# Graph attention, 8192 nodes: the adjacency fetched in 3 MB pieces from a layout with partitions outside

**Profiler page.** One profiled execution on the slowest core, in us unless ns is written; L12 is line 12 of the kernel. 1 busy time (PEld: TensorE's weight loads), 2 busy tenths in 40 slices (PEclk: granted clock), 3 DMA queues, 4 the chain that ended last, 5 costly groups with the idle time before them and its releaser, 6 DMA issues.

```text
span 787.6 us, 16460 instructions
## 1 busy us (share of the span) xinstructions
PE 355.8 (45%) x6364; PEld 310.3 (39%) x6364; DVE 422.0 (54%) x1730; ACT 609.8 (77%) x543; POOL 426.3 (54%) x403
## 2 busy tenths in 40 slices
PE   5941323527262543536262443727263453654342
PEld 5931213516161433526161442626152342553242
DVE  4583335282543728274553729264462757645785
ACT  2895676887888888797988879796989888779543
POOL 1010567557372856647373856737373777545670
PEclk9955555756565575757566565656556575675657
DMA  8999999999999999999999999999999999999310
GB/s 346 428 378 430 420 405 407 406 420 406 419 406 414 413 408 413 408 418 406 415 412 406 413 406 414 408 413 408 408 412 408 416 402 401 415 391 333 118 42 23
DMA packets 36016, 299.58 MB, mean 380 GB/s; under 512 B 9434, under 2 KB 11498, under 8 KB 18912
## 3 DMA queue, kind: packets, MB, share of 16 engines
q1 hardware_dynamic: 20448, 272.90, 84.4%
q0 software_dynamic: 12896, 21.54, 8.0%
q10 hardware_dynamic: 2592, 4.06, 1.4%
HBM read 298.32 MB, written 8.45 MB: 390 GB/s over the span
## 4 chain that ended last, share of the span: by engine, by line
DMA 52%; ACT 20%; DVE 12%; issue 9%; PE 6%; ACTq 0%; DVEq 0%
DMA adj_ring<-adj_t 52%; ACT mask_ring L435 15%; PE psum L1115 2%; PE psum L1084 1%; ACT L444 1%; PE psum L1069 1%; ACT agg L445 1%; DVE left L614 1%; ACT y_out L461 1%; DVE word L612 1%; DVE word L617 1%; DVE stats L803 1%; ACT expd L444 1%; ACT x_turn L473 1%; DVE res L798 1%
## 5 line engine op out<-in xcount | busy, mean ns | idle before, releaser
L435 ACT ACTIVATE mask_ring<-adj_ring,half 128x2048 bf16<-128x2048 int32 x256 | 498.6, 2000 | 121.0 <-DMA adj_ring<-adj_t 114.1
L407 POOL DMA_INDIRECT vals<-table,nbr_i x320 | 356.4, 1114 | 252.5 <-DVE nbr_i L666 126.1
L1084 PE MATMUL psum<-pack,mask_ring 128*128 128x8 bf16 x4096 | 147.5, 168 | 360.6 <-ACT mask_ring L435 360.2
L1084 PEld LDWEIGHTS psum<-pack,mask_ring 128*128 128x128 bf16 x4096 | 130.8, 103 | 398.8 <-ACT mask_ring L435 392.6
L612 DVE MAX8 word<-psum 128x8 f32<-128x512 f32 x64 | 44.4, 693 | 318.3 <-PE psum L1084 318.1
L1115 PE MATMUL psum<-vals,ident 128*128 128x129 f32 x640 | 114.6, 340 | 12.2 <-ACT agg L445 8.1
L1115 PEld LDWEIGHTS psum<-vals,ident 128*128 128x128 f32 x640 | 102.0, 245 | 12.6 <-issue 8.2
L413 POOL DMA_INDIRECT vals<-table,over_i x64 | 64.1, 1002 | 41.8 <-DVE over_i L746 20.9
L766 DVE TENSOR_TENSOR vals<-vals,wgt 128x2580 f32<-128x2580 f32 (+2 forms) x20 | 46.3, 2317 | 0.7
L617 DVE MAX8 word<-left 128x8 f32<-128x512 f32 x64 | 44.5, 695 | 2.2
L614 DVE MATCH_REPLACE8 left<-word,psum 128x512 f32<-128x512 f32 x64 | 43.6, 681 | 0.0
(11 more groups left out here) (132 smaller groups left out, 464.3 us busy)
## 6 DMA issues: line engine op xcount, KB each, us to landing
adj_ring<-adj_t SPq DMA_DIRECT2D x127, 2048.0 KB, 18.3
vals<-table,nbr_i POOLq DMA_INDIRECT x320, 7.0
table<-vals POOLq DMA_DIRECT2D x4, 1040.0 KB, 21.6
x_all<-x SPq DMA_DIRECT2D x8, 512.0 KB, 6.5
out<-y_out ACTq DMA_DIRECT2D x13, 256.0 KB, 11.3
adj_ring<-adj_t SPq DMA_DIRECT2D x2, 1024.0 KB, 10.4
vals<-table,over_i POOLq DMA_INDIRECT x64, 6.8
out<-y_out ACTq DMA_DIRECT2D x5, 128.0 KB, 1.8
```

The lines of the kernel that those rows point to most:

```text
L407: nc.gpsimd.indirect_dma_start(out=found[:, k, t, s, :], out_offset=None, in_=table, in_offset=bass.IndirectOffsetOnAxis(ap=nbr_i[:, k, t, ...
L435: nc.scalar.activation(mask_ring[:, n % RM].rearrange("p q i -> p (q i)"), adj_ring[:, m % RA, n % DS * CJ:(n % DS + 1) * CJ].rearrange("p ...
L1084: op = nc.tensor.matmul(psum[:, it % 4, at:at + WJ], mask_ring[:, n % RM, q, :], pack[:, :], start=False, stop=True, skip_group_check=True)
```

**Starting point.**

- median of three runs: 792.76 us (792.44 to 793.77)
- profiled execution, its own time: 789.61 us
- its span: 787.6 us
- ScalarE busy: 609.8 us (77%)
- VectorE, GpSimd, TensorE busy: 422.0, 426.3, 355.8 us
- DMA moved: 299.58 MB, mean 380 GB/s
- adjacency on the chain that ended last: 52% of the span

**Computes.**

```python
Wh  = x @ W                                   # x: 8192 x 128
e   = leaky_relu(Wh @ a[:128] + (Wh @ a[128:]).T, 0.2)
att = softmax(where(adj > 0, e, -9e15), axis=1)   # adj: 8192 x 8192 int32, about 4 ones in a row
out = layernorm(x + elu(att @ Wh))
```

**Modification.** The host lays the adjacency out with the partition outermost: each partition's 2 MB lie together, tile after tile, and a row has 2176 elements (8.7 KB) of padding behind it. A fetch takes three chunks (3 MB, 24 KB from each partition's row) into a ring of three slots; a piece may span two tiles. The last four chunks come as pieces of two, one and one. A fetch into a slot waits until all chunks of the piece that was in it are masked. The ring grows from 64 to 72 KB a partition; to make room, `agg` and `expd` share memory with the startup buffer `x_turn`, and `spread` lies in the part of `vals` behind `found`.

```diff
-    DS = CH // DC
-    RA = 4
+    SC = 3
+    RA = 3
...
+    NC = NT * CH
+    pieces = [(k, SC) for k in range(0, NC - 4, SC)] + [(NC - 4, 2), (NC - 2, 1), (NC - 1, 1)]
+    piece_of = [m for m, (first, some) in enumerate(pieces) for _ in range(some)]
...
-        adj_ring = sb("adj_ring", [P, RA, DJ, P], I32)
+        adj_ring = sb("adj_ring", [P, RA, SC * CJ, P], I32)
...
-        x_turn = sb("x_turn", [P, 4, WF * P])
+        parts = sb("parts", [P, 2, 2, TG, F])
+        x_turn = parts.rearrange("p a b t f -> p (a b t f)")[:, 0:4 * WF * P].rearrange("p (k n) -> p k n", k=4)
+        agg, expd = parts[:, 0], parts[:, 1]
...
+        spread = vals.rearrange("p t f -> p (t f)")[:, GB:GB + 2 * TG * P].rearrange("p (b t i) -> p b t i", b=2, t=TG)
...
-            for m in range(NT * DC):
-                slot = m % RA
+            for m, (first, some) in enumerate(pieces):
                 if m >= RA:
-                    sp.wait_ge(s_mask, DS * (m - RA + 1))
-                if m < NT * DC - 1:
-                    sp.dma_start(adj_ring[:, slot].rearrange("p q i -> p (q i)"), adj_t[m]).then_inc(s_adj[slot], 16)
-                else:
...
+                    sp.wait_ge(s_mask, pieces[m - RA + 1][0])
+                sp.dma_start(adj_ring[:, m % RA, 0:some * CJ].rearrange("p q i -> p (q i)"),
+                             adj_t[:, first * CJ * P:(first + some) * CJ * P]).then_inc(s_adj[m % RA], 16)
...
             def sign(n):
-                m = n // DS
...
+                m = piece_of[n]
+                q = (n - pieces[m][0]) * CJ
+                act.wait_ge(s_adj[m % RA], m // RA * 16 + 16)
                 if n >= RM:
                     act.wait_ge(s_pack, n - RM + 1)
                 nc.scalar.activation(mask_ring[:, n % RM].rearrange("p q i -> p (q i)"),
-                                     adj_ring[:, m % RA, n % DS * CJ:(n % DS + 1) * CJ].rearrange("p q i -> p (q i)"),
+                                     adj_ring[:, m % RA, q:q + CJ].rearrange("p q i -> p (q i)"),
                                      ACT.Sign, bias=half[:, :]).then_inc(s_mask, 1)
...
-    adj_t = adj.reshape(128, tiles, 128, chunks, tiles // chunks).transpose(1, 3, 2, 4, 0)
+    adj_t = np.zeros((128, tiles * 8192 + 2176), np.int32)
+    adj_t[:, 0:tiles * 8192] = adj.reshape(128, tiles, 128, tiles).transpose(2, 1, 3, 0).reshape(128, -1)
```

More of the change, by code:

```diff
@@ L144, in gat_norm @@
         over_w = sb("over_w", [P, TG])
-        spread = sb("spread", [P, 2, TG, P])
         wgt = sb("wgt", [P, TG, ND])
@@ L158, in gat_norm @@
         rden = sb("rden", [P, 2, TG, 1])
-        agg = sb("agg", [P, 2, TG, F])
-        expd = sb("expd", [P, 2, TG, F])
         res = sb("res", [P, 2, TG, F])
@@ L242, in gat_norm @@
         s_ylast = sem("s_ylast")
-        s_adj_last = sem("s_adj_last")
         s_out = [sem(f"s_out{k}") for k in range(2)]
@@ L357, in _ @@
                         with sp.Fori(0, DC) as c:
-                            sp.dma_start(adj_ring[:, 0].rearrange("p q i -> p (q i)"),
-                                         adj_t[bass.ds(g * DC + c, 1)].rearrange("o p n -> (o p) n")
-                                         ).then_inc(c_adj, 16)
+                            sp.dma_start(adj_ring[:, 0, 0:DJ].rearrange("p q i -> p (q i)"),
+                                         adj_t[:, bass.ds((g * DC + c) * DJ * P, DJ * P)]).then_inc(c_adj, 16)
                             sp.wait_ge(c_seen, (g * 2 + sweep) * DC + c + 1)
@@ L1203 @@
     w = np.ascontiguousarray(L0_gnn_W)
-    tiles, chunks = 64, 2
-    adj_t = adj.reshape(128, tiles, 128, chunks, tiles // chunks).transpose(1, 3, 2, 4, 0)
+    tiles = 64
+    adj_t = np.zeros((128, tiles * 8192 + 2176), np.int32)
+    adj_t[:, 0:tiles * 8192] = adj.reshape(128, tiles, 128, tiles).transpose(2, 1, 3, 0).reshape(128, -1)
     arrays = {
-        "adj_t": np.ascontiguousarray(adj_t).reshape(tiles * chunks, 128, -1),
+        "adj_t": adj_t,
         "x_t": np.ascontiguousarray(x.reshape(128, tiles, 128).transpose(2, 1, 0)).reshape(128, -1),
```

**Effect.** Slower: a run takes 1.4% more time than it did.

The kernel became slower: 804.12 us against 793.12 us for the kernel before on the same chip, ratio 1.0136 (95% interval 1.0116 to 1.0156). One of the four executions of the kernel after ran in a slow state and took 1049.38 us; it counts in the median of 804.12 us but not in the ratio, and without it the median is 803.50 us (803.41 to 804.75). The profiled execution took 803.41 us, its span 801.4 us, 13.8 us longer than the span before. The profiled execution of the kernel before took 789.61 us, 3.5 us less than its median, so a few us between the two profiles prove nothing.

The account below looks back on a forecast made before the run. Transfers were taken to bound the kernel up to 700 us, compute the end. 792.8 - 3.4 (larger requests) - 1.3 (head start) + 1.3 (landings) gave about 789.4 us; predicted 789.5, range 780 to 803.

Parts of the forecast that it names:

- What bounds the kernel: Whole kernel: transfers bind it from 20 to 700 us at 400 to 430 GB/s; behind 720 us the end hangs on compute.
- Larger requests make the stream 0.5% faster: Adjacency stream: 24 KB a partition instead of 16 KB, a third fewer requests, saves 0.5% of 680 us, 3.4 us.
- The head start of the ninth chunk: At the start: 1 MB more in the ring, 2.5 us at 411 GB/s, about half showing; 1.3 us saved.
- Slots freed after three masks: Ring: a slot frees after 6.0 us instead of 4.0; about 15 us still queued, enough except where ScalarE is held up long.
- landings of three chunks: Tail: three chunks arriving at once cost about half a chunk, 1.3 us.
- shared buffers: agg, expd and spread placed on older buffers: no added wait.
- strided rows: Adjacency reads, within the slower case: perhaps slower than one contiguous block, so row sums come late; no size of its own.
- the late gathers: Gathers sharing engines with the stream may land late and stall ScalarE, 1 to 2 us in each of some 13 batches.
- the way to the other side: Strongest slower case: late gathers or slow strided rows empty the ring, about 808 us; slower by over 0.2% had chance 0.31.

**Why the prediction was wrong.**

The main cause: fetching the adjacency with 24 KB a partition makes the gathers of the neighbour rows land late (10.4 us in the median instead of 7.0, 13.7 instead of 6.8 for the far neighbours, up to 30.72 us in the tail). In the tail the batches follow each other closely. VectorE stands 14.95 and 2.18 us for the rows of one batch of two tiles, the reciprocals of the batch ahead of it come late, and ScalarE waits 17.76 us for them instead of 3.19. The masks stand still behind that, the ring stays full, and the DMA engines idle (share 0.30 from 700 to 720 us, 0.96 before). With the layout, the ring and its releases kept and only the tail's fetches cut into halves of 12 KB a partition, the kernel took 791.49 us instead of 803.50 (804.12 with all four executions), ratio 0.9994 (0.9975 to 1.0012) to the kernel before.

- *What bounds the kernel.* It was said that the stream bounds it up to 700 us, and compute behind that. This holds for both kernels up to about 690 us (the slice near 50 us of the kernel before, with 378 GB/s, lies below the 400 to 430 that the forecast read). The forecast then took the tail's compute as fixed, and only shifted it. The tail is also bound by the gathers, which come over the same DMA engines as the stream.

- *Larger requests make the stream 0.5% faster, 3.4 us.* Little or nothing of this term shows in the middle: 412 GB/s against 411 from 300 to 400 us, and 409 to 412 in three kernels with 24 KB against 410 from 400 to 500 us. Where no gathers run (60 to 80 us) it was 431 to 436 against 429 GB/s, but that lasts for little of the time. Halves of 12 KB everywhere showed the other direction: 404 GB/s from 400 to 600 us, and 797.5 us. The gain had been taken as going on above 16 KB, and under gathers hardly any of it is left.

- *The head start of the ninth chunk, 1.3 us.* The stream is faster from 40 to 60 us: 410 GB/s instead of 377, and 395 and 391 in two other kernels with the same ring and 24 KB there. At the exponentials of the last batch of four tiles, at 690 us, the profiled kernel was 1.33 us ahead. Forecast were 4.7 us up to the tail (3.4 and 1.3). Since the profiled execution of the kernel before was 3.5 us faster than its median, this doesn't tell how much of the 4.7 us was there. With only the tail's fetches halved, the kernel took 791.49 us against 792.71 for the kernel before, and those 1.2 us are not clear of noise.

- *Slots freed after three masks, landings of three chunks, shared buffers, strided rows.* None of them shows a cost; the 1.3 us that the sum had for the landings was not measured by itself. ScalarE's waits on the adjacency fell from 114.1 to 104.3 us, and the kernel of 791.49 us has all of these. With the layout put back to contiguous blocks and 24 KB kept, the kernel took 805.82 us, so the rows' stride has no part in the loss.

- *The step that failed: the late gathers.* In the forecast's sum they were put at nothing. They stood there only as the way to the other side, with 1 to 2 us in each of some 13 batches, about 808 us. The mechanism was the right one and the place was wrong, so that 808 comes close to 803.50 is in part luck. In the batches of four tiles there is slack between the gathers and VectorE's use of them: gathers land up to 22.3 us after their issue from 200 to 590 us (8.7 before), and still VectorE waits for none from 200 to 640 us. The program takes the rows of a batch of four five tiles after it has decoded their indices, and those of the second batch of two three tiles after. All is lost at one place, where ScalarE's wait grows by 17.76 - 3.19 = 14.6 us in the two profiles (the medians lie 803.50 - 793.12 = 10.4 us apart). The landing time of 7.0 us in the page before was read as a latency, to be lengthened a little. It should have been read as a queue: how fast do gathers leave it, compared with the rate at which GpSimd fills it?

That rate is in the trace. In the tail of the kernel after, 12 gathers land in 22.24 us, one in 1.85 us, and GpSimd issues one in 1.30 us as long as it does not pause. So the queue grows by 0.55 us with each. An estimate fits this: the page before counts 12896 packets on the gathers' queue, which also carries the stores of the table, so at most 33 for each of 384 gathers, about two on each of 16 engines; a packet of 24 KB at 430 GB/s / 16 engines takes 0.91 us; if each packet of a gather lets one of the stream go first, a gather costs 1.83 us at 24 KB, 1.22 us at 16 KB and 0.91 us at 12 KB. Only the first is above 1.30 us. (The time of the gathers' own packets is left out.) The landing times go the same way: 13.7, 6.8 and 5.9 us for the far neighbours.

The packets that the trace counts bear this out. In 14 us of a burst in which GpSimd issues without a pause, the kernel after (274 to 288 us) moved 240 packets of the gathers' queue and 239 of the stream's, one for one, with 1.87 us for 32 packets of a gather. At 16 KB (the kernel before, same stretch) it was 342 and 351, with 1.31 us for 32, the pace of the issues, and at 12 KB everywhere (275 to 289 us) 340 and 470: there the gathers' queue has pauses, and the stream gets the rest. So the kernel before was just short of the point at which its gathers queue up. The Trainium skill says in "DMA: Bandwidth & Descriptors", section "Queues, rings and completion order", that each DMA engine goes round the queues for which it has work and changes over only between packets; the trace agrees with that, with 240 packets against 239 and 1.85 us for a gather of about two packets an engine. Cutting a fetch in half also halves the whole transfer (3 to 1.5 MB); that the size of its packets is what counts rests on these numbers and not on a run by itself.

What stays open is how much of the 12.0 us is queue that had built up before the tail. The lateness does not grow over the run: gathers land after 22.3 us at most from 200 to 590 us, and again from 630 to 645 us. It builds up in each batch of four, and part of it is still there when the next batch begins. With 12 KB up to chunk 215 and 24 KB behind it, the kernel took 802.34 us and the wait of ScalarE was 11.30 us, and not 17.76. So the burst in the tail makes the stall alone, and gathers that were late when it began probably lengthen it.

**What to carry to other kernels.**

When a transfer is made larger, look at who else uses the same engines: here the time of one packet of the stream was what a gather's packet had to wait at each of its turns. Compare the rate at which the small ones are issued (here one in 1.30 us) with the rate at which they can leave (here one in 1.85 us) in the burst where they are densest, and look for the place with the least slack behind them, here the tail. If the larger size is wanted elsewhere, use smaller pieces just there: this took the loss away here, 791.49 us, though it gave no gain over the kernel before either.

**What the runs showed of the hardware.**

The size of the stream's packets set its rate mostly downward: 12 KB a partition gave 404 GB/s beside gathers from 400 to 500 us, 16 KB 410, and 24 KB 409 to 412 in three kernels, at a DMA share of 1.00 to 1.01 in all of them. A third fewer packets were thus worth next to nothing to the stream, and they doubled the landing time of the far gathers, from 6.8 to 13.7 us. While both queues had work, the engines moved one packet of a gather for one of the stream (240 and 239 in 14 us), though the ones held 0.35 MB and the others 5.41 MB.
